# Unread products of zeros on TensorE in the slot stage's norm waits

### What does this kernel compute?

```python
for _ in range(T):
    prev = slots
    q = _ln(slots, lnq_g, lnq_b) @ wq + bq
    logits = jnp.einsum('bnd,bkd->bnk', k, q) / scale
    attn = jax.nn.softmax(logits, axis=-1) + EPS_ATTN
    attn = attn / jnp.sum(attn, axis=1, keepdims=True)
    upd = jnp.einsum('bnk,bnd->bkd', attn, v)
    slots = upd @ wu + bu + prev
    h = _ln(slots, lnm_g, lnm_b) @ w1 + b1
    slots = jax.nn.gelu(h, approximate=False) @ w2 + b2 + slots
    slots = _ln(slots + x_cls[:, None, :], lnp_g, lnp_b)
```

### What does the change do?

One bf16 tile of zeros, written once by VectorE ahead of the loop, and a helper in TensorE's program that multiplies it by the bf16 identity into a PSUM bank that nobody reads at that time. It is called four times in a step: 32 products ahead of the first transposes, 8 between those of pair 0 and pair 1, 14 behind the wu products, and 6 between pair 0 and pair 1 of the second transposes. No semaphore is added or moved.

```diff
--- before.py
+++ after.py
@@ -352,6 +352,7 @@
         updT, rcount = sb("updT", [P, PAIRS, PTOK]), sb("rcount", [P, PAIRS, PT])
         mid, mn, mnT = sb("mid", [P, PAIRS, PT, D]), sb("mn", [P, PAIRS, PT, D]), sb("mnT", [P, PAIRS, PTOK])
         hT = sb("hT", [P, PAIRS, PTOK])
+        still = sb("still", [P, 512], BF16)
 
         def everywhere(i):
             return row[:, i, :].unsqueeze(1).to_broadcast([P, PT, D])
@@ -409,6 +410,7 @@
             @block.vector
             def _(dve):
                 steps = Steps(dve, sig["vector_steps"])
+                dve.memset(still[:], 0.0)
                 dve.wait_ge(sig["context_in"], 32)
                 for p in range(PAIRS):
                     last = dve.bn_stats(cstats[:, p, :], context[:, p, :])
@@ -449,7 +451,15 @@
             with engines_pass(nc) as (block, sig):
                 @block.tensor
                 def _(pe):
+                    def keep_busy(bank, n):
+
+                        for _ in range(n):
+                            pe.matmul(psum[:, bank, :], cst["ident_bf"][:], still[:], start=True, stop=True)
+
+                    keep_busy(7, 32)
                     for p in range(PAIRS):
+                        if p == 1:
+                            keep_busy(7, 8)
                         pe.wait_ge(sig["nq_normed"], p + 1)
                         turn_tensor(pe, cst["ident"], psum[:, p, :], lambda t: sn[:, p, t, :]).then_inc(sig["slots_turned"], 1)
                     for p in range(PAIRS):
@@ -478,7 +488,10 @@
                         for t in range(PT):
                             last = pe.matmul(psum[:, 4 + p, P * t:P * t + P], updT[:, p, P * t:P * t + P], wu, start=True, stop=True)
                         last.then_inc(sig["wu_ready"], 1)
+                    keep_busy(3, 14)
                     for p in range(PAIRS):
+                        if p == 1:
+                            keep_busy(3, 6)
                         pe.wait_ge(sig["nm_normed"], p + 1)
                         turn_tensor(pe, cst["ident"], psum[:, p, :], lambda t: mn[:, p, t, :]).then_inc(sig["mid_turned"], 1)
                     for p in range(PAIRS):
```

### Where does the old version spend its time?

The page is one execution under the profiler, slowest core; times in us unless marked ns, Lnnn a source line. Parts: engine busy times, 40 slices in busy tenths (PEclk is TensorE's granted clock), DMA queues, the critical chain, the costliest instruction groups (busy, mean ns, idle before and its releaser), DMA issues. The chain is left out here.

```text
span 5430.3 us, 111244 instructions
## 1 busy us (share of the span) xinstructions
PE 4614.9 (85%) x45321; PEld 3101.4 (57%) x45321; DVE 2883.8 (53%) x9510; ACT 2083.1 (38%) x4120; POOL 574.5 (11%) x1302
## 2 busy tenths in 40 slices
PE   4479999999999965889898888998778988788784
PEld 2356777777777753555555555555434665465463
DVE  6634555555555534776667777666455223433333
ACT  2233333333333322656656656666433332222221
POOL 3301111111111122111111111111000000000000
PEclk7689999999999986999999999999888998788886
DMA  0010000000000012000000000000010000000000
GB/s 25 2 32 9 2 2 2 2 2 2 2 2 2 2 57 58 2 7 6 4 9 4 4 9 4 7 1 1 1 40 1 1 38 6 1 1 1 1 1 9
DMA packets 32271, 49.21 MB, mean 9 GB/s; under 512 B 8244, under 2 KB 23638, under 8 KB 31136
## 3 DMA queue, kind: packets, MB, share of 16 engines
q1 hardware_dynamic: 28448, 38.27, 2.2%
q10 hardware_dynamic: 2304, 2.11, 0.1%
q0 software_dynamic: 1024, 1.78, 0.1%
HBM read 37.72 MB, written 4.19 MB: 8 GB/s over the span
## 5 line engine op out<-in xcount | busy, mean ns | idle before, releaser
L2286 DVE TENSOR_REDUCE l_m<-psum 128x2 bf16<-128x512 f32 x768 | 503.4, 692 | 151.9 <-PE psum L1891 149.7
L1160 PE MATMUL psum<-g_still,ident_bf 128*128 128x256 bf16 (+3 forms) x1808 | 488.1, 295 | 1.5 <-PEq L58 1.5
L2162 ACT ACTIVATE l_probs<-psum,l_mcol 128x1024 f32<-128x1024 f32 x384 | 406.3, 1109 | 159.9 <-PE psum L1929 159.9
L1171 PE MATMUL psum<-g_gx,ident 128*128 128x128 f32 x1536 | 415.9, 389 | 0.0
L1891 PE MATMUL psum<-l_kb,l_qmb 32*128 32x256 bf16 x1536 | 295.4, 273 | 55.9 <-DVE l_m L2286 52.2
L1239 ACT ACTIVATE g_th<-g_pre 128x256 f32<-128x256 f32 x512 | 191.4, 417 | 316.4 <-DVE g_pre L1272 316.4
L1171 PEld LDWEIGHTS psum<-g_gx,ident 128*128 128x128 f32 x1536 | 279.4, 195 | 12.6
L1929 PE MATMUL psum<-l_qm,l_keys 32*128 32x256 f32 x3072 | 265.8, 419 | 13.3 <-issue 13.3
L2173 ACT COPY l_heads_out<-psum 128x256 f32<-128x256 f32 (+1 forms) x292 | 130.0, 445 | 371.5 <-PE psum L1955 189.2
L1272 DVE TENSOR_TENSOR g_pre<-g_encp,psum 128x256 f32<-128x256 f32 x512 | 192.6, 417 | 133.2 <-PE psum L1189 122.6
L1955 PE MATMUL psum<-l_probs,l_v 128*32 128x256 f32 x3072 | 222.4, 410 | 46.6 <-DVE l_o L2326 29.1
(11 more groups left out here) (564 smaller groups left out, 9734.4 us busy)
## 6 DMA issues: line engine op xcount, KB each, us to landing
s_w<-in_S_w SPq DMA_DIRECT2D x16, 256.0 KB, 5.3
f_w<-in_F_w SPq DMA_DIRECT2D x2, 2048.0 KB, 12.5
l_wf<-in_L_W SPq DMA_DIRECT2D x6, 576.0 KB, 3.8
l_w<-in_L_W SPq DMA_DIRECT2D x1, 3072.0 KB, 10.3
l_nw<-in_L_nw SPq DMA_DIRECT2D x1, 2304.0 KB, 8.0
l_wc<-in_L_W SPq DMA_DIRECT2D x6, 384.0 KB, 3.0
h_w<-in_H_W ACTq DMA_DIRECT2D x16, 129.0 KB, 3.1
h_w<-in_H_W SPq DMA_DIRECT2D x16, 129.0 KB, 3.0
```

Source lines behind the costliest of these rows:

```text
L1160: pe.matmul(psum[:, bank, 0:cols], cst["ident_bf"][:], still[:, 0:cols], start=True, stop=True)
L1171: pe.matmul(psum[:, bank, 0:P], cst["ident"][:], repeated(gx(gate, s)), start=True, stop=False)
L2162: act.activation(probs[:, u % 2, chunk, :].rearrange("p (g n) -> p g n", g=GROUP), psum[:, 0:GROUP, S * chunk:S * chunk + S], ACT.Exp, bia ...
L2286: dve.tensor_reduce(place, psum[:, c.bank(("max", u, g)), 0:x.tiles * x.width] .rearrange("p (t k) -> p t k", t=x.tiles), AX.X, ALU.min)\
```

### How long did it take before?

| | us |
|---|---|
| time, median of 3 runs (lowest, highest) | 5433.77 (5428.09, 5434.39) |
| the profiled execution's own time | 5432.08 |
| its span | 5430.3 |
| TensorE busy | 4614.9 (85%) |
| VectorE busy | 2883.8 (53%) |
| mean granted clock | 0.914 |

### Faster or slower?

The kernel needs nearly the same time, 0.4% less.

The kernel became faster: 5409.05 us (median of 20 runs, 5398.55 to 5424.59) against 5427.49 us (20 runs, 5422.23 to 5439.87) for the kernel before, 18.4 us less by the medians. The ratio of the times, changed to before, is 0.996, with a 95% interval of 0.9953 to 0.9968. The profiled execution took 5415.57 us, its span is 5413.8 us, its mean granted clock 0.918 (before: 5432.08, 5430.3, 0.914).

What follows compares the result with a forecast made beforehand. In the slot stage, TensorE's bursts behind VectorE's norms, on the path, start at the lower clock. Gains of 5.1 (q), 4 (w1) and 5 to 6 us (attention, wu), about 14.5, take 5433.8 to 5419 us, range 5408 to 5429.

Steps and rivals of the forecast that it cites:

- The waits hide the products: Slot stage: delay from the 32 and 8 products mostly disappears in pair 3's 4.07 us wait; 14 fit into 7.6 us.
- The q projection goes from 5.08 to 5.75 us down to 3.73, worth 5.1 us: Slot stage, burst behind the first norm: q at w2's length in all three steps gives 1.35 + 2.02 + 1.74 = 5.1 us.
- w2's 3.73 us: Step 2 of the slot stage: w2, with as many columns per pair, took 3.73 us once the granted clock was 1.00.
- w1 is worth 5.2 us, of which 4 were counted, since the 14 products end about 4 us before the norm: Slot stage, behind the second norm: w1 at 3.73 us gives 5.2 us; 4 counted, as the clock may fall again.
- A fall of the clock inside attention may be avoided in some steps; half of it counted, 5 to 6 us: Attention and wu: denser start may avoid the fall, about 2 us and 1.2 to 2 us; half counted over three steps.

### Why was the prediction right in its direction and too small?

The main cause of the measured outcome: the products of zeros put TensorE at its higher clock level in the q projection, attention, wu and w1 of the slot stage (q took 3.60 us instead of 5.08 to 5.75), which ends 25.8 us earlier (next stage at 240.8 us instead of 266.6 in the profiled executions); the rest of the kernel, whose program is the same, takes 9.3 us more in the same traces, with the clock's swings. By the medians over 20 runs the kernel is 18.4 us faster (5427.49 to 5409.05 us).

- *The waits hide the products.* Right. The 32 products ahead of the first transposes took 9.4 us and ended behind the first pair's norm, but with them, and the 8 behind them, the last pair still waited 1.52 us for VectorE.
- *The q projection goes from 5.08 to 5.75 us down to 3.73, worth 5.1 us.* Right: 3.60 us, worth 5.5. With 8 columns per product instead of 512 it stayed at 5.42 to 5.88 us and the time did not move (ratio 1.0008, 0.9992 to 1.0023), so the clock is the cause and not the instructions. The sum took w2's 3.73 us for the length at the higher level; it is a little less.
- *w1 is worth 5.2 us, of which 4 were counted, since the 14 products end about 4 us before the norm.* They ended 4.76 us before, and the clock did fall ahead of the second transposes (0.50 at 138 to 144 us), but it was back ahead of w1, behind the transposes and the 6 products between them: w1 took 3.60 us in all three steps, worth 5.6 us. With the 8 and the 14 left out and the 6 kept, it did so in one step of three.
- *A fall of the clock inside attention may be avoided in some steps; half of it counted, 5 to 6 us.* This is the step that failed, in size and in its reason: it is the term of the sum that was furthest off. None of the three steps had a fall in the profiled execution, and attention with wu gained 12.1 us (17.41 to 11.13 us and 40.72 to 34.86 us in sums over the steps). Nor is the denser start enough: with the first norm's 32 and 8 products alone, q took 3.60 us and the clock still fell in all three steps, in both of its executions, and the next stage began at 261 us. Filling the 1.77 us wait between logits and attention with 8 more products took the fall away in all three steps (247.7 us). In the changed kernel the falls were 0, 0 and 1 of three steps in three executions; in the step of that one fall the 32 products took 9.91 us, in the eight steps without a fall 9.22 to 9.43, so there the clock had risen later. Part of the 12.1 us is thus the luck of where the clock rose, for which the prediction had no term.
- *Left out: the last pair's transposes*, which also ran at the higher level: 0.49 instead of 0.90 us from their start to that of q and of w1, 2.5 us in all. The four terms come to 25.8 us against about 14.5 counted.
- *Left out: what the rest of the kernel does.* It was taken as unchanged. It took 5169 to 5182 us in three executions of the changed kernel and 5163 to 5164 in two of the kernel before. The largest loss was in the GLU stage (777 to 785 us against 764 to 770, at a granted clock of 0.83 to 0.84 against 0.85 to 0.86); the block ahead of it took 542 to 550 us against 559 and 539, so parts swing against each other. Whether the change does this stays open: the GLU stage took 763.8 or 763.9 us in five of the six executions of other variants, and 777.2 in one execution of a variant that took 763.9 in another.
- The predicted 5419 us started from a median of three runs, 5433.8; over 20 runs it is 5427.5. The gain of 14.5 us forecast stands against 18.4 measured by the medians, or 21.7 by the ratio (0.004 x 5427.5); from 5427.5 the forecast time is only 8.5 us less, under half of what was measured. That 5409 us still lies in the forecast range of 5408 to 5429 is partly luck: the slot stage gave 11.3 us more than counted, and the rest of the kernel took 9.3 us of it back in these traces.

The Trainium skill, in "TensorE: Matmul & The Clock Gate", section "Part 1: The HAM clock gate", says that the default state is the throttled one and activity releases it, and that the chip's observation runs freely, not reset by a kernel's start. The traces agree with both: TensorE stood at 0.50 when the first products began and at 1.00 from 108 us of step 2 on, and the same changed kernel had a fall inside attention in step 1 in one execution and none in two others. The section "HAM oscillation" of the same page of the Trainium skill tells of waits for DMA between short bursts that put the clock back each time. Here a wait for VectorE of 3.35 us ahead of the last pair did so, with the 8 products between the pairs left out, and one of 1.52 us did not.

### What carries over to other kernels?

Where TensorE comes out of a wait on another engine's chain and the granted clock of the windows shows the lower level while its work runs, unread products in that wait pay, provided they end before the last operand that the burst needs, not before the first. Look for every place where the clock falls, not only the one ahead of the large burst: here, with the first norm's products alone, the fall behind a 1.77 us wait cost 13.6 us in three steps, and eight products in that wait took it away in all three, early or late as the clock had risen. Without them it held in some executions and steps and not in others, so one trace that shows no fall does not show that the clock holds. Judge such a change by the stage's own end in the trace as well as by the total, for the later stages swing by more than it brings (5153 to 5182 us in eleven executions, against 25.8 us).

### What did the runs show of the hardware that was not expected?

- Waits of TensorE of 1.0 to 2.6 us ahead of the last pair's transposes left the clock up in the runs with all the first norm's products; 3.2 to 3.6 us, without the 8 between the pairs, did not. The length of the wait alone does not decide: ahead of the second norm's last pair, with the 32 and 6 products alone, waits of 2.37 and 2.22 us ended in a fall. A wait of 1.77 us followed by attention's 64-row and one-column products let it fall in 6 of 6 steps with the first norm's products alone, and in 1 of 9 steps of the changed kernel; with 8 products in the wait it fell in none of 3.
- 32 products of 512 columns raised the clock from 0.50 to 1.00 in all three steps of the changed kernel's first trace; 32 of 8 columns, issued in 1.01 us, left it at 0.50.
- The GLU stage took 763.8 or 763.9 us in six executions of eleven, and 770 to 785 us in the five others, with one and the same program: at a granted clock of 0.83 instead of 0.86 it took 2.7% longer (784.8 / 763.9 = 1.027).
